# Two heads' scores in two 64-row tiles of TensorE's array, with k's parts moved in 16 transfers

## Chip, cores and metric

One core of one Trainium2 chip. The metric is the device time of the kernel in microseconds (us). The kernel before takes 301.35 us, the median of three runs (300.61 to 301.61).

## The reference, cut to what matters

A decoder layer over x of 8 batches x 256 tokens x 128 with a context of 8 x 512 x 128: self-attention with one score matrix, cross-attention with 16 heads of 8 elements, and 8 experts of which each token takes one, each followed by a layernorm. The change is in the cross-attention:

```python
q = (queries @ Wq + bq).reshape(B, L, H, E)     # L = 256, H = 16, E = 8
k = (keys @ Wk + bk).reshape(B, S, H, E)        # S = 512
v = (values @ Wv + bv).reshape(B, S, H, E)
scores = jnp.einsum('blhe,bshe->bhls', q, k)
A = jax.nn.softmax(scale * scores, axis=-1)
V = jnp.einsum('bhls,bshd->blhd', A, v)
```

## The kernel before, in words

The kernel is one program with five instruction streams (TensorE, ScalarE, VectorE, GpSimd, SyncE) that wait on semaphores. An opening prepares batches 0 and 1; `rounds` (L300) then runs rounds i = 0 to 8, and the experts follow. In round i, TensorE does the cross-attention of batch i (rounds 0 to 7) and, in between, small steps for its neighbours: the end of batch i-1 (y2, x2T, lg, ct), the projections of batch i+1 (q2, k2, v2) and the self-attention of batch i+2 (qk1, s1, p1T, v1, y1, x1T). The order is written by hand: `SLOTS` (L38) says after which of the 16 chunks a step stands, and `DVE_ORDER` (L50) gives VectorE's order.

A chunk c is a group g of four heads and a tile kt of 128 keys (g = c // 4, kt = c % 4). `scores` (L485) fills `psS[:, c % 2]`, 128 keys x 4 heads x 256 queries; ScalarE takes the exponential of it into `p2` (L553); `times_v` (L500) multiplies with v in four column tiles. TensorE's order in chunk c is scores(c+1), the small steps of the slot, times_v(c) (L511 to L522). In chunk 15, scores(i+1, 0) of the next batch comes first, and it waits for `kst_in` and `qst_in` of that batch (L489, L490). All small steps in the rounds are cut into four 32-column tiles too (`mm_columns`, L388, used for `beside_scores`, L398); only the opening, the last round and the experts use the whole array.

To keep precision with bf16 operands, q and k are each split into three bf16 pieces, high, middle and low. A score is the sum of eight products of pieces (`PIECES_OF_ROWS`, L21), laid along the contraction: 8 products x 8 elements x 2 heads (one head pair u of U = 8) = 128 rows. In `kst[:, p, u]` row 16n + 2e + half holds element e of head 2u + half of the n-th product's piece of k. `qst[:, p, half, u]` has the same rows, but a block of columns for each half, and in the block of one half the rows of the other are zero: GpSimd clears them once at the start (L843), and transfers write only the others. So one matmul with 512 columns gives both heads of the pair for 32 keys. Per chunk there are 2 head pairs x 4 column tiles = 8 matmuls.

The pieces get there by DMA. k2 is split by VectorE (L593, L595) and GpSimd (`pieces_of_k`, L785); SyncE's `move_k` (L321) waits for the last piece and issues 8 transfers of kst, each from 128 rows of `ksplit` with 1 KB to 16 rows of kst with 8 KB. `store_q` (L317) writes q's pieces to the DRAM tensor `q_parts` in one transfer, and `load_q` (L292) reads them back into qst in six, of 24, 24 and 16 rows for each half. In the rounds, SyncE's order is: rows of x, outputs to DRAM (L359) and back into oT (L366), store_q, move_k, load_q, the next context, x and background weights (L348 to L380). VectorE's steps k2 and q2 wait until the transfers of the batch before have landed (L617, L622). In the opening, move_k(-1) comes at L337 and store_q and load_q at L341 to L343; three of the six transfers are issued by ScalarE (L573), and both engines wait for the cleared qst (L342, L572).

Of the kernel before, what the change touches and what calls it, by code (L numbers as in the profile page):

```python
# [6 lines left out]
F32 = mybir.dt.float32  # L7
F32R = mybir.dt.float32r
BF16 = mybir.dt.bfloat16
# [6 lines left out]
P = 128  # L16
LN_EPS = 1e-5
H, E = 16, 8
G, J = 4, 4
NP = 3  # L20
PIECES_OF_ROWS = ((0, 0), (1, 0), (2, 0), (0, 1), (1, 1), (2, 1), (0, 2), (1, 2))  # L21
U = H // 2
# [155 lines left out]
def attention(nc, ctx, w, io):  # L178

    B, S, D = io["x"].shape  # L180
# [8 lines left out]
    def sb(name, shape, dt=F32):  # L189
        return ctx.enter_context(nc.sbuf_tensor(name, shape, dt))  # L190

    def sem(name):
        return w["whole"].enter_context(nc.semaphore(name))
# [21 lines left out]
    qsplit = sb("qsplit", [P, NP, S], BF16)  # L215
    ksplit = sb("ksplit", [P, NP, SC], BF16)
# [2 lines left out]
    sq = sb("sq", [P, S], BF16)  # L219
    sk = sb("sk", [P, SC], BF16)  # L220
    kst = sb("kst", [P, 2, U, SC], BF16)
    qst = sb("qst", [P, 2, 2, U, S], BF16)
    vaug = sb("vaug", [P, 2, KT, H, 32])
    NP2 = 4
    p2 = sb("p2", [P, NP2, J * S])
# [13 lines left out]
    half = sb("half", [P, QT])  # L239
    warm = sb("warm_exp", [P, 1])  # L240
    NE = w["next_slot"].shape[1]
    r = routing_buffers(sb, QT, NE)
    qd = nc.dram_tensor("q_parts", [NP, P, S], BF16).ap()
    step_of_numbers = sb("step_of_numbers", [P, QT, 4], I32)
    od = nc.dram_tensor("outputs_and_sums", [P, G, S], F32).ap()

    psS = ctx.enter_context(nc.psum_tensor("psS", [P, 2, J * S], F32))
    psO = ctx.enter_context(nc.psum_tensor("psO", [P, G, S], F32))
# [33 lines left out]
    worst_all = sb("worst_all", [1, 1])  # L282
    sq_ready, sk_ready = sem("sq_ready"), sem("sk_ready")
    heads_ready, vaug_cleared = sem("heads_ready"), sem("vaug_cleared")
    qd_in, kst_in, qst_in, qst_cleared = (sem(n) for n in ("qd_in", "kst_in", "qst_in", "qst_cleared"))
    ROWS = len(PIECES_OF_ROWS)
    QD_IN, QST_IN, KST_IN = 16, 6 * 16, ROWS * 16
    scores_done, probs_ready, pv_done, o_taken = (sem(n) for n in ("scores_done", "probs_ready", "pv_done", "o_taken"))

    block = w["block"]  # L290
# [1 line left out]
    def load_q(eng, i, q, halves):  # L292
        eng.wait_ge(qd_in, QD_IN * (i + 2))
        for first in range(0, ROWS, NP):
            n = min(NP, ROWS - first)
            for half in halves:
                eng.dma_start(qst[16 * first + half:16 * (first + n):2, q, half].rearrange("p u s -> p (u s)"),
                              qd[0:n].rearrange("n (e h u) s -> h (n e) (u s)", h=2, u=U)[half]).then_inc(qst_in, 16)

    def rounds(eng, one):  # L300

# [3 lines left out]
    @block.sync  # L305
    def _(sp):
        for dst, src in w["first_loads"]:
            sp.dma_start(dst, src).then_inc(w["first_in"], 16)
        load_x = lambda b: sp.dma_start(xTb[:, b % 2], io["xT"][:, bass.ds(b * S, S)]).then_inc(xT_in[b % 2], 16)
        load_rows = lambda b: sp.dma_start(xrow[:], x_t[bass.ds(b, 1)].rearrange("b p t d -> p (b t) d")).then_inc(xrow_in, 16)  # L310
        load_ctx = lambda b: sp.dma_start(ctxb[:], io["ctxT"][:, bass.ds(b * SC, SC)]).then_inc(ctx_in, 16)
        def load_next_x(i):
            if i + 4 < B:
                sp.wait_ge(*filled_by("v1", i))
                load_x(i + 4)

        def store_q(i):  # L317
            sp.wait_ge(qlow_ready, i + 2)
            sp.dma_start(qd.rearrange("n p s -> p n s"), qsplit[:]).then_inc(qd_in, 16)

        def move_k(i, q):  # L321
            sp.wait_ge(klow_ready, i + 2)
            for n, (_, piece) in enumerate(PIECES_OF_ROWS):
                sp.dma_start(kst[16 * n:16 * n + 16, q], ksplit[:, piece]).then_inc(kst_in, 16)

        def load_background():
            for dst, src in itertools.islice(background, 2):
                sp.dma_start(dst, src).then_inc(w["background_in"], 16)

        background = iter(w["background"])  # L330
        load_x(0)
        load_ctx(0)
        load_rows(0)
        load_x(1)
        sp.wait_ge(xb_ready, 1)
        load_rows(1)
        move_k(-1, 0)  # L337
        sp.wait_ge(*filled_by("v2", -1))
        load_ctx(1)
        load_next_x(-2)  # L340
        store_q(-1)  # L341
        sp.wait_ge(qst_cleared, 1)  # L342
        load_q(sp, -1, 0, (0,))  # L343
        sp.wait_ge(xb_ready, 2)
        load_rows(2)
        load_next_x(-1)

        def one(i, p, steps):  # L348
            if 0 < i + 3 < B:
                sp.wait_ge(xb_ready, i + 3)  # L350
                load_rows(i + 3)
            if i == B:
                sp.wait_ge(next_ready, 1)
                fill_up(sp, w, range(NE // 2), QT + 1, filled_up)
            if "attended" in steps:
                sp.wait_ge(o_taken, 2 * i)
                if i > 1:
                    sp.wait_ge(att_in, 32 * (i - 1))
                sp.dma_start(od, oS[:]).then_inc(o_out, 16)  # L359
            if "attended" in steps:  # L360
                sp.wait_ge(o_out, 16 * i)
                if i > 1:
                    sp.wait_ge(aT_ready, i - 1)
                for n in range(2):
                    rows = od.rearrange("(j r) g s -> r g j s", j=J)[E * n:E * n + E]
                    sp.dma_start(oT[:, n], rows.rearrange("e g j s -> (e g) j s")).then_inc(att_in, 16)  # L366
            if "k2" in steps:
                q = 1 - p
                sp.wait_ge(qst_in, QST_IN * (i + 1))
                store_q(i)  # L370
                if i >= 1:
                    sp.wait_ge(scores_done, CH * i)
                move_k(i, q)
                load_q(sp, i, q, (0, 1))
                sp.wait_ge(*filled_by("v2", i))
                if i + 2 < B:
                    load_ctx(i + 2)
                load_next_x(i)
                sp.wait_ge(w["empty_ready"], 2)
                load_background()  # L380
        rounds(sp, one)

    @block.tensor
    def _(pe):
        def mm_whole(out_, l, r, start=True, stop=True, **k):
            return nc.tensor.matmul(out_, l, r, start=start, stop=stop, **k)  # L386
# [98 lines left out]
        def scores(i, p, c):  # L485

            g, kt = c // KT, c % KT
            if c == 0:
                pe.wait_ge(kst_in, KST_IN * (i + 1))  # L489
                pe.wait_ge(qst_in, QST_IN * (i + 1))  # L490
            if c >= 2 or i > 0:
                pe.wait_ge(probs_ready, CH * i + c - 1)
            for jj in range(J // 2):
                u = J // 2 * g + jj
                for n in range(P // 32):
                    last = mm_whole(psS[32 * n:32 * n + 32, c % 2, jj * 2 * S:(jj + 1) * 2 * S],
                              kst[:, p, u, kt * P + 32 * n:kt * P + 32 * n + 32], qst[:, p, :, u, :], tile_position=(0, 32 * n))
            last.then_inc(scores_done, 1)

        def times_v(i, p, c):  # L500

            g, kt = c // KT, c % KT
            if c % 8 == 0 and (i > 0):
                pe.wait_ge(o_taken, 2 * i - 1 + c // 8)
            pe.wait_ge(probs_ready, CH * i + c + 1)
            for j in range(J):
                last = mm_whole(psO[32 * j:32 * j + 32, g, :], vaug[:, p, kt, G * g + j, :], p2[:, c % NP2, j * S:(j + 1) * S],
                          start=kt == 0, stop=kt == KT - 1, tile_position=(0, 32 * j), skip_group_check=True)
            last.then_inc(pv_done, 1)

# [20 lines left out]
    def _(act):  # L531
# [37 lines left out]
        exponentials(-2)  # L569
        projected(-1)  # L570
        exponentials(-1)
        act.wait_ge(qst_cleared, 1)  # L572
        load_q(act, -1, 0, (1,))  # L573
        rounds(act, one)
        act.wait_ge(next_ready, 1)
# [194 lines left out]
    def _(pool):  # L770
        Q = nc.gpsimd
# [68 lines left out]

        Q.memset(half[:], -0.5).then_inc(half_set, 1)

        Q.memset(qst[:].rearrange("p b h u s -> p (b h u s)").bitcast(F32), 0.0).then_inc(qst_cleared, 1)  # L843
        Q.memset(vaug[:, :, :, :, 2 * E:32], 0.0).then_inc(vaug_cleared, 1)
        Q.memset(vaug[:, :, :, :, E:2 * E], 1.0).then_inc(vaug_cleared, 1)
        Q.memset(w["empty"][:, 0:D], 0.0).then_inc(w["empty_ready"], 1)
# [20 lines left out]
def exact_attention(nc, ctx, w, io):  # L867


    B, S, D = io["x"].shape  # L870
# [12 lines left out]
    qsplit = sb("e_qsplit", [P, 2, S], F32R)  # L883
    ksplit = sb("e_ksplit", [P, 2, SC], F32R)
    kst = sb("e_kst", [P, G, SC], F32R)
    qst = sb("e_qst", [P, G, J, S], F32R)
    vaug = sb("e_vaug", [P, KT, H, 32])
    m2 = sb("e_maxima", [P, QT, J, G])
    msplit = sb("e_msplit", [H, 2, S], F32R)
    p2 = sb("e_p2", [P, 2, J * S])  # L890
# [15 lines left out]
    half = sb("e_half", [P, QT])  # L906
# [41 lines left out]
    block = w["block"]  # L948

    def rows_of(parts, j):  # L950
        return parts.rearrange("(e h g m) s -> h m e g s", h=2, e=E, g=G)[j % 2, j // 2]

    @block.sync
    def _(sp):
# [487 lines left out]
def _laid_out(x, ctx_1024, **inputs):  # L1442
# [4 lines left out]
    B, S, D = x.shape  # L1447
# [6 lines left out]
    out["gate_up"] = plain(gate_up.transpose(2, 0, 1))  # L1454
    out["down"] = plain(inputs["L0_ffn_down_w"].transpose(0, 2, 1))
    p = np.arange(P)
    half, element, pair = p // U % 2, p // H, p % U
    by_pair = (2 * pair + half) * E + element
    f32 = lambda *a: [x.astype(np.float32) for x in a]
    out["first_weights"] = np.concatenate(  # L1460
# [34 lines left out]
```

## Time and profile before

| | |
|---|---|
| median of 3 runs | 301.35 us |
| profiled execution, own time | 304.83 us |
| its span | 303.0 us |
| mean granted TensorE clock | 0.917 |
| busy: TensorE / VectorE / ScalarE / GpSimd | 251.1 / 171.0 / 169.9 / 120.0 us |
| DMA queue q1 (issued by SyncE) | 30.56 MB, 45.0% of 16 engines' span |
| longest chain, by engine | PE 51%, DMA 13%, issue 12%, POOL 10% |

The profile is one execution, recorded by the hardware. PE is TensorE's matmul, PEld its weight load, ACT ScalarE, DVE VectorE, POOL GpSimd, SP SyncE; "SPq" and "ACTq" are their queues, where issues of transfers are shown. A busy share over the whole span mixes stages: the opening (to about 34 us), the rounds (to about 210 us) and the last round with the experts after them. The chain follows back from the last instruction to what released each one. Matmuls overlap, so the distance of two starts says more than a duration.

### The profile page before, as it was taken

How to read it: one execution, taken by the hardware profiler on the slowest of the kernel's cores; microseconds unless marked ns; L12 is line 12 of the kernel's file. 1: busy time of each engine (PE TensorE's matmuls, PEld its weight loads, DVE VectorE, ACT ScalarE, POOL GpSimd, SP SyncE). 2: the span in 40 equal slices, each digit the busy share in tenths (PEclk: the TensorE clock that was granted, in tenths of full speed). 3: DMA queues.
4: the chain of work that ended last, by engine and by line, in shares of the span. 5: the costliest groups of instructions: out<-in, count | busy, mean ns of one | idle time of the engine just before them, and what ended most of it. 6: DMA issues, size and time to landing. Idle time of an engine off the chain costs nothing.

```text
span 303.0 us, 10386 instructions
## 1 busy us (share of the span) xinstructions
PE 251.1 (83%) x4101; PEld 165.2 (55%) x4102; DVE 171.0 (56%) x527; ACT 169.9 (56%) x250; POOL 120.0 (40%) x162
## 2 busy tenths in 40 slices
PE   0946699999999999999999999978312999999950
PEld 0634265476576576567566555334111578778740
DVE  0454344567848866866866855164561166776760
ACT  1410277887786787787778778975100245545420
POOL 9422350250381381371372261202120036767772
PEclk9985599999999999999999999999655599999995
DMA  7095438759767768768869586300901223000000
GB/s 219 21 133 113 94 79 132 229 150 137 244 157 145 228 165 145 236 153 135 250 147 147 170 173 117 109 16 14 225 11 40 63 64 83 26 18 29 23 19 6
DMA packets 33988, 35.31 MB, mean 117 GB/s; under 512 B 3969, under 2 KB 29316, under 8 KB 33936
## 3 DMA queue, kind: packets, MB, share of 16 engines
q1 hardware_dynamic: 30696, 30.56, 45.0%
q0 software_dynamic: 1248, 2.14, 2.7%
q10 hardware_dynamic: 1992, 1.90, 2.6%
q8 instruction: 35, 0.57, 0.9%
q14 instruction: 17, 0.14, 0.2%
HBM read 17.13 MB, written 9.52 MB: 88 GB/s over the span
## 4 chain that ended last, share of the span: by engine, by line
PE 51%; DMA 13%; issue 12%; POOL 10%; DVE 7%; ACT 3%; SPq 1%; ACTq 1%; POOLq 0%; DVEq 0%
PE psO L386 15%; PE psS L386 14%; PE psX L386 10%; PE psY L386 8%; POOL out L1366 8%; DMA oT<-outputs_and_sums 3%; DMA outputs_and_sums<-oS 3%; DMA slots<-x2s,slot 3%; ACT p L553 2%; DMA xTb<-xT 2%; DVE rden L712 2%; PE psG L1261 2%; DMA qst<-q_parts 1%; PE psU L1261 1%; DVE oS L612 1%
## 5 line engine op out<-in xcount | busy, mean ns | idle before, releaser
L553 ACT ACTIVATE p<-psS 128x1024 f32<-128x1024 f32 x128 | 127.1, 1024 | 47.8 <-PE psS L386 46.7
L386 PE MATMUL psO<-p,vaug 128*32 128x256 f32 x1024 | 80.3, 382 | 3.0 <-ACT p L553 1.8
L386 PE MATMUL psS<-qst,kst 128*32 128x512 bf16 x1024 | 80.2, 383 | 1.0 <-DMA qst<-q_parts 1.0
L386 PEld LDWEIGHTS psS<-qst,kst 128*32 128x32 bf16 x1024 | 31.6, 97 | 23.6 <-issue 1.9
L386 PEld LDWEIGHTS psO<-p,vaug 128*32 128x32 f32 x1024 | 29.5, 109 | 25.5 <-ACT p L553 13.1
L1366 POOL DMA_INDIRECT out<-y,xs x23 | 23.9, 1037 | 5.1 <-issue 5.1
L1231 DVE TENSOR_TENSOR hid<-silu,psU 128x352 f32<-128x352 f32 x23 | 12.0, 521 | 24.6 <-ACT silu L1333 24.6
L835 POOL DMA_INDIRECT slots<-x2s,slot x16 | 16.3, 1018 | 23.6 <-DVE slot L122 20.3
L1362 POOL TENSOR_TENSOR rstd<-ve,half 128x1 f32<-128x1 f32 x23 | 13.0, 566 | 29.2 <-DVE ve L1248 29.0
L1333 ACT ACTIVATE silu<-psG 128x352 f32<-128x352 f32 x23 | 10.7, 464 | 21.4 <-PE psU L1261 21.4
L1261 PE MATMUL psG<-gu,xsT 128*128 x46 | 19.7, 514 | 1.0 <-ACT xsT L1324 1.0
L1261 PE MATMUL psYs<-down_sb,hidT 128*128 x138 | 19.4, 276 | 1.3 <-ACT hidT L1340 1.3
L1261 PEld LDWEIGHTS psYs<-down_sb,hidT 128*128 128x128 f32 x138 | 17.3, 191 | 5.1 <-issue 4.9
L803 POOL TENSOR_TENSOR rstd<-ve,half 128x2 f32<-128x2 f32 x8 | 5.7, 708 | 33.5 <-DVE ve L608 33.5
L1261 PE MATMUL psU<-gu,xsT 128*128 x46 | 18.8, 492 | 0.0
L1340 ACT ACTIVATE hidT<-psH 128x384 f32<-128x384 f32 x23 | 11.3, 491 | 11.7 <-PE psH L1285 11.7
L712 DVE RECIPROCAL rden<-oT 128x256 f32<-128x256 f32 x7 | 12.2, 1748 | 8.6 <-DMA oT<-outputs_and_sums 8.5
L825 POOL TENSOR_TENSOR rstd<-ve,half 128x2 f32<-128x2 f32 x8 | 5.7, 716 | 26.0 <-DVE ve L608 26.0
L1269 PE MATMUL psXs<-first_weights_sb,xs 128*128 128x128 f32 x23 | 6.8, 294 | 9.9 <-DMA xs<-slots 9.9
L1324 ACT ACTIVATE xsT<-psXs 128x128 f32<-128x128 f32 x23 | 6.3, 272 | 14.6 <-PE psXs L1269 14.6
L645 DVE TENSOR_REDUCE negmax<-psY 128x2 f32<-128x512 f32 x8 | 5.5, 689 | 15.8 <-PE psY L386 15.8
L386 PE MATMUL psY<-xTb,first_weights_sb 128*32 128x256 f32 (+1 forms) x100 | 8.3, 391 | 6.9 <-DMA xTb<-xT 6.9
(164 smaller groups left out, 417.4 us busy)
## 6 DMA issues: line engine op xcount, KB each, us to landing
kst<-ksplit SPq DMA_DIRECT2D x64, 128.0 KB, 4.6
outputs_and_sums<-oS SPq DMA_DIRECT2D x7, 512.0 KB, 2.6
qst<-q_parts SPq DMA_DIRECT2D x30, 96.0 KB
gu<-gate_up SPq DMA_DIRECT2D x8, 352.0 KB, 4.5
ctxb<-ctxT SPq DMA_DIRECT2D x8, 256.0 KB, 3.6
oT<-outputs_and_sums SPq DMA_DIRECT2D x14, 128.0 KB
q_parts<-qsplit SPq DMA_DIRECT2D x8, 192.0 KB
xs<-slots SPq DMA_DIRECT2D x23, 66.0 KB, 1.9
```

The costliest lines, as they stand in the source:

```text
L386: return nc.tensor.matmul(out_, l, r, start=start, stop=stop, **k)
L553: nc.scalar.activation(p2[:, c % NP2, :], psS[:, c % 2, :], ACT.Exp, scale=SCALE, bias=-CEILING).then_inc(probs_ready, 1)
L712: V.reciprocal(rden[:], oT[:, 1]).then_inc(rden_ready, 1)
L835: Q.indirect_dma_start(out=w["slots"], out_offset=bass.IndirectOffsetOnAxis(ap=r["slot"][:, n:n + 1], axis=0), in_=x2s[:, n, :], in_offset ...
L1231: V.tensor_tensor(hid[:, s % 2, 0:F], silu[:, s % 2, :], psU[:, s % 2, 0:F], ALU.mult).then_inc(hid_ready, 1)
L1261: return nc.tensor.matmul(out_, l, r, start=start, stop=stop)
L1269: nc.tensor.transpose(psX[:, 0:P], xs[:, s, 0:D], w["ident"]).then_inc(xT_done, 1)
L1324: nc.scalar.activation(xsT[:, s % 2, :], psX[:, 0:P], ACT.Identity).then_inc(xT_taken, 1)
L1333: nc.scalar.activation(silu[:, s % 2, :], psG[:, s % 2, 0:F], ACT.Silu).then_inc(silu_ready, 1)
L1340: nc.scalar.activation(hidT[:, (s - 1) % 2].rearrange("p n t -> p (n t)"), psH[:, 0:FC * P], ACT.Identity).then_inc(hT_taken, 1)
L1362: Q.tensor_tensor(rstd3[:, q:q + 1], ve3[:, q:q + 1], half3[:], ALU.pow).then_inc(rstd3_ready, 1)
L1366: Q.indirect_dma_start(out=out, out_offset=bass.IndirectOffsetOnAxis(ap=xs[:, s - 1, D:D + 1].bitcast(U32), axis=0), in_=y3[:, s - 1, :], ...
```

## The change

The rows of the contraction are sorted by half: rows 0 to 63 hold the first head of each pair (row 8n + e), rows 64 to 127 the second. qst loses its second block of columns, the zeros and the clearing of them. A score matmul takes 64 rows, 128 keys and 256 queries; per chunk there are 2 pairs x 2 halves = 4, at tile positions (0, 0) and (64, 0), and the two halves write to different banks of psS. The order of the heads in a chunk's psS and p2 changes with it, and times_v reads the slices in the new order. move_k issues 16 transfers, each from 64 rows of ksplit to 8 rows of kst, store_q two, of 64 rows each; load_q as many as before. Columns of the weights of q and k are permuted on the host, and `rows_of` of the exact path follows.

```diff
-    qst = sb("qst", [P, 2, 2, U, S], BF16)
+    qst = sb("qst", [P, 2, U, S], BF16)
...
-    qd = nc.dram_tensor("q_parts", [NP, P, S], BF16).ap()
+    qd = nc.dram_tensor("q_parts", [2, NP, P // 2, S], BF16).ap()
...
-    ROWS = len(PIECES_OF_ROWS)
-    QD_IN, QST_IN, KST_IN = 16, 6 * 16, ROWS * 16
+    ROWS, HALF = len(PIECES_OF_ROWS), P // 2
+    QD_IN, QST_IN, KST_IN = 2 * 16, 6 * 16, 2 * ROWS * 16
...
             for half in halves:
-                eng.dma_start(qst[16 * first + half:16 * (first + n):2, q, half].rearrange("p u s -> p (u s)"),
-                              qd[0:n].rearrange("n (e h u) s -> h (n e) (u s)", h=2, u=U)[half]).then_inc(qst_in, 16)
+                rows = HALF * half + E * first
+                eng.dma_start(qst[rows:rows + E * n, q].rearrange("p u s -> p (u s)"),
+                              qd[half, 0:n].rearrange("n (e u) s -> (n e) (u s)", u=U)).then_inc(qst_in, 16)
...
             sp.wait_ge(qlow_ready, i + 2)
-            sp.dma_start(qd.rearrange("n p s -> p n s"), qsplit[:]).then_inc(qd_in, 16)
+            for half in range(2):
+                sp.dma_start(qd[half].rearrange("n p s -> p n s"), qsplit[HALF * half:HALF * half + HALF]).then_inc(qd_in, 16)
...
             for n, (_, piece) in enumerate(PIECES_OF_ROWS):
-                sp.dma_start(kst[16 * n:16 * n + 16, q], ksplit[:, piece]).then_inc(kst_in, 16)
+                for half in range(2):
+                    rows = HALF * half + E * n
+                    sp.dma_start(kst[rows:rows + E, q], ksplit[HALF * half:HALF * half + HALF, piece]).then_inc(kst_in, 16)
...
-        sp.wait_ge(qst_cleared, 1)
         load_q(sp, -1, 0, (0,))
...
-                for n in range(P // 32):
-                    last = mm_whole(psS[32 * n:32 * n + 32, c % 2, jj * 2 * S:(jj + 1) * 2 * S],
-                              kst[:, p, u, kt * P + 32 * n:kt * P + 32 * n + 32], qst[:, p, :, u, :], tile_position=(0, 32 * n))
+                for half in range(2):
+                    rows, block_ = slice(HALF * half, HALF * half + HALF), J // 2 * half + jj
+                    last = mm_whole(psS[:, c % 2, block_ * S:(block_ + 1) * S],
+                                    kst[rows, p, u, kt * P:(kt + 1) * P], qst[rows, p, u, :], tile_position=(HALF * half, 0))
...
-                last = mm_whole(psO[32 * j:32 * j + 32, g, :], vaug[:, p, kt, G * g + j, :], p2[:, c % NP2, j * S:(j + 1) * S],
+                last = mm_whole(psO[32 * j:32 * j + 32, g, :], vaug[:, p, kt, G * g + j, :], p2[:, c % NP2, (j % 2 * 2 + j // 2) * S:(j % 2 * 2 + j // 2 + 1) * S],
...
-        act.wait_ge(qst_cleared, 1)
         load_q(act, -1, 0, (1,))
...
-        Q.memset(qst[:].rearrange("p b h u s -> p (b h u s)").bitcast(F32), 0.0).then_inc(qst_cleared, 1)
...
-        return parts.rearrange("(e h g m) s -> h m e g s", h=2, e=E, g=G)[j % 2, j // 2]
+        return parts.rearrange("(h e g m) s -> h m e g s", h=2, e=E, g=G)[j % 2, j // 2]
...
-    half, element, pair = p // U % 2, p // H, p % U
+    half, element, pair = p // (P // 2), p // U % E, p % U
```

## Rows read from the trace of the kernel before

**Rows 1.** Windows from:to: us, busy (count) per engine, PEclk, DMA share, GB/s.

```profile
124.40:146.70 22.30, 22.26 (x516) 14.90 (x512) 16.01 (x46) 17.54 (x23) 9.57 (x14) 1.00 0.75 171
169.00:190.00 21.00, 19.70 (x408) 11.06 (x400) 13.30 (x34) 16.34 (x17) 7.42 (x10) 1.00 0.66 143
190.00:209.00 19.00, 16.49 (x316) 8.16 (x316) 6.91 (x21) 15.21 (x17) 2.93 (x4) 1.00 0.15 51
```

**Rows 2.** Costliest groups, the exponentials: busy us, mean ns, idle before.

```profile
L553 ACT ACTIVATE p<-psS 128x1024 f32<-128x1024 f32 x128 | 127.1, 1024 | 47.8 <-PE psS L386 46.7
```

**Rows 3.** Timeline of TensorE, ends of rounds 3 and 4: start, us, instructions.

```profile
124.39 0.61 PE L386 MATMUL psS<-qst,kst 128*32 128x512 bf16 x8
124.82 0.62 PE L386 MATMUL psY<-first_weights_sb,x 128*32 128x128 f32 x16
125.26 0.61 PE L386 MATMUL psO<-p,vaug 128*32 128x256 f32 x8
125.69 0.61 PE L386 MATMUL psS<-qst,kst 128*32 128x512 bf16 x8
126.12 0.61 PE L386 MATMUL psY<-x1T,weights_sb 128*32 128x256 f32 x8
126.55 1.04 PE L386 MATMUL psX<-ctxb,weights_sb 128*32 128x512 f32 x8
...
146.66 0.61 PE L386 MATMUL psS<-qst,kst 128*32 128x512 bf16 x8
```

**Rows 4.** Timeline of SyncE's queue in the same round: start, us, issues.

```profile
129.29 1.69 SPq L366 DMA_DIRECT2D oT<-outputs_and_sums  x2
131.06 0.54 SPq L319 DMA_DIRECT2D q_parts<-qsplit  x1
131.70 6.45 SPq L324 DMA_DIRECT2D kst<-ksplit  x8
138.20 4.91 SPq L297 DMA_DIRECT2D qst<-q_parts  x6
```

**Rows 5.** Windows, columns as in rows 1, around the end of qst.

```profile
142.00:143.00 1.00, 1.00 (x27) 0.69 (x20) 0.87 (x4) 0.71 (x2) 0.00 (x0) 1.00 0.51 172
143.00:144.00 1.00, 0.98 (x34) 0.67 (x24) 0.69 (x4) 1.00 (x2) 0.52 (x1) 1.00 0.17 53
```

**Rows 6.** Timeline of GpSimd in the opening.

```profile
0.76 3.51 POOL L843 MEMSET qst<- 128x4096 f32 x1
```

**Rows 7.** Timeline of SyncE's queue in the opening.

```profile
14.04 5.24 SPq L324 DMA_DIRECT2D kst<-ksplit  x8
...
25.27 0.39 SPq L319 DMA_DIRECT2D q_parts<-qsplit  x1
```

**Rows 8.** DMA queues, and all issues of ScalarE: count, KB, us to landing.

```profile
q1 hardware_dynamic: 30696, 30.56, 45.0%
...
q10 hardware_dynamic: 1992, 1.90, 2.6%
...
slots<-empty ACTq DMA_DIRECT2D x4, 198.0 KB, 5.0
weights_sb<-weights ACTq DMA_DIRECT2D x1, 615.5 KB, 4.7
...
bias_rows_sb<-bias_rows ACTq DMA_DIRECT2D x1, 192.0 KB, 6.0
qst<-q_parts ACTq DMA_DIRECT2D x2, 96.0 KB
...
qst<-q_parts ACTq DMA_DIRECT2D x1, 64.0 KB
```

**Rows 9.** Windows of the opening, columns as in rows 1.

```profile
21.00:22.00 1.00, 0.39 (x2) 0.23 (x2) 0.42 (x1) 0.00 (x0) 0.87 (x2) 0.50 1.18 121
...
24.00:25.00 1.00, 0.91 (x5) 0.92 (x5) 0.03 (x1) 0.00 (x0) 0.82 (x2) 0.50 0.85 268
```

**Rows 10.** Timeline of TensorE at the head of round 0: k2.

```profile
36.25 1.69 PE L386 MATMUL psX<-ctxb,weights_sb 128*32 128x512 f32 x8
```

More of the change, by code:

```diff
@@ L284, in attention @@
     heads_ready, vaug_cleared = sem("heads_ready"), sem("vaug_cleared")
-    qd_in, kst_in, qst_in, qst_cleared = (sem(n) for n in ("qd_in", "kst_in", "qst_in", "qst_cleared"))
-    ROWS = len(PIECES_OF_ROWS)
-    QD_IN, QST_IN, KST_IN = 16, 6 * 16, ROWS * 16
+    qd_in, kst_in, qst_in = (sem(n) for n in ("qd_in", "kst_in", "qst_in"))
+    ROWS, HALF = len(PIECES_OF_ROWS), P // 2
+    QD_IN, QST_IN, KST_IN = 2 * 16, 6 * 16, 2 * ROWS * 16
     scores_done, probs_ready, pv_done, o_taken = (sem(n) for n in ("scores_done", "probs_ready", "pv_done", "o_taken"))
```

## Prediction, made before the changed kernel was run

> **What bounds the kernel now.** I read the busy times of whole rounds first, then one round in order of time on TensorE and on SyncE, then the DMA queues, and last the opening, where the same transfers run almost alone.
>
> Between scores(i, 0) at 124.39 and scores(i+1, 0) at 146.66 lies one round, 22.27 us. TensorE is busy in 22.26 of 22.3 us of it [rows 1]; ScalarE has 17.54, VectorE 16.01. So six of the eight rounds, the 0th to the 5th, are bound by TensorE. Round 6 takes 21.0 and round 7 19.0 us, where TensorE has 19.70 and 16.49 and ScalarE's 16 exponentials of 1.02 us fill most of the rest [rows 1, 2]. The starts in TensorE's timeline show the pace [rows 3]: eight score matmuls take 0.43 us (124.39 to 124.82), and times_v 0.43 too (125.26 to 125.69). The scores are thus 16 x 0.43 = 6.9 us of a round. A view of TensorE alone says: halve them and win.
>
> The other thing to see is a loop that almost fills the round. q2 and k2 are computed at 126.12 and 126.55 for the next batch [rows 3]; their pieces are split by VectorE and GpSimd; SyncE finishes oT's issues at 130.98, issues q_parts at 131.06, eight transfers of kst from 131.70 to 138.15 and six of qst from 138.20 to 143.11 [rows 4]. The DMA engines' share falls from 0.51 to 0.17 after 143 [rows 5], so I take qst as landed near 143.9. scores(i+1, 0) waits for exactly these at 146.66. The slack is 2.7 us out of 22.3: small for a change that touches these transfers.
>
> **The change, part by part.**
>
> *Scores.* Per chunk, eight matmuls with 512 columns become four with 256, two at a time in disjoint row halves. If two row tiles run beside each other as four column tiles do now, a chunk takes 0.22 in place of 0.43 us and a round loses 16 x 0.215 = 3.4 us of TensorE. The ends of this price are 0 (the tiles take turns: four times 256 columns is the 1024 of now) and 3.4. Psum blocks of the two halves are in different banks, and the rotated slices of p2 in times_v move no work. I take 3.4, but it only counts as long as TensorE is what ends last.
>
> *Switching tile shape.* Every step in a round now uses the 128 x 32 form; after the change each chunk goes to 64 rows and back. No row shows a switch without an idle gap beside it. From below it is nothing; from above, both sides of the scores expose the tail of a group: 0.61 us from first start to last end against a pace of 0.43 [rows 3], 0.18, twice per chunk, 5.8 us a round. The forecast takes the exposed cost as nothing, because TensorE then waits for DMA anyway; its cover is that wait, and without it the 5.8 are the third rival. The Trainium skill (TensorEngine Tiling (Array Packing), Key Properties) says that a change of tiling mode drains TensorE; by that rule the upper end is the right one, and no run so far shows it.
>
> *The memset* of qst takes 3.51 us from 0.76 on [rows 6], and what waits for it stands behind q_parts, which goes out at 25.27 [rows 7]: nothing, with 21 us of cover. *q_parts* in two issues: 0.37 to 0.55 us more on SyncE ahead of kst, 0.5 taken in a round; in the opening it is before a longer wait, 0.1. *qst*: as many transfers, rows and bytes; rows now lie side by side. Nothing either way. The rearranged weights and the rows of the exact path: nothing, that path isn't run.
>
> *kst in 16 transfers.* Same 1 KB rows, same 1 MB, but a transfer writes 8 rows in place of 16. This is the step that I think decides. How many of the 16 DMA engines does a transfer use? The queue counts answer for another shape [rows 8]. ScalarE's queue q10 has nine transfers: weights and bias with 128 rows each, four of slots with 3 x 128, and qst with 24, 24 and 16 rows, together 128 + 128 + 1536 + 64 = 1856 data packets. The page counts 1992, so 136 are left for completions. With one for each engine used, nine transfers on 16 would leave 144; 7 x 16 + 2 x 12 gives 136 exactly. So the 24-row transfers ran on 12 engines, a divisor of their rows, and 8 rows can be expected on 8. The Trainium skill (DMA: Bandwidth & Descriptors, "Why a DMA increments its semaphore by 16 and not by 1") has this as a rule: the largest count up to 16 that divides the slowest dimension of both sides; the packet count agrees, and for 8 rows from 64 it gives 8.
>
> What half the engines cost: in the opening, kst runs nearly alone, at 121 GB/s and a DMA share of 1.18, and makes way for faster transfers in the slice from 24 on [rows 9]. 1.05 MB at that rate are 8.7 us, from about 15.5 to 24.2. That is 7.5 GB/s for each engine. On 8 engines of the same pace it is 60 GB/s and 17.4 us, +8.7. The ends: +0 if the 8 engines go twice as fast (they can: 268 GB/s right afterwards, 17 for each [rows 9]), +8.7 if they keep their pace. I take +8.7: engines at a share over 1 that move little are held up at the written rows, and with half the rows each has as many neighbours as before. The Trainium skill (SBUF — State Buffer, Door 1) gives a reason: four neighbouring partitions share one of 16 ports, which together carry 435 GB/s. By an estimate from it 16 rows reach four ports and 109 GB/s, near the 121 seen, and 8 rows two ports and 54, which makes kst 19 us, two more than in my sum.
>
> *SyncE's issues*: 16 in place of 8. An issue costs 0.65 us now (5.24/8 in the opening, [rows 7]); half size between 0.35, as the short ones, and 0.65. At most 10.4 us, which is below 17.4, so SyncE is hidden behind the engines.
>
> **Sum.** For a full round: +8.7 (kst) +0.5 (second q_parts) -2.7 (slack used up) -0.4 (two score chunks ahead of q2 are 0.2 shorter) = 6.1. TensorE then stands idle for about 22.3 - 3.4 = 18.9 of work against 28.4, nine us. In the opening, after such gaps, the granted clock is 0.50, which is 1.2 GHz [rows 9]; k2 takes 1.69 us in the head of round 0 against 1.04 at full clock [rows 3, 10]. Between the wait and the end of k2 lie 2.6 us of such work, all in the loop: 0 to +2.6, and I take 1.3. So +7.4 a round, 29.7 us.
> - opening: kst +8.7, less about 1.5 by which it lay ahead of q_parts (24.2 against 25.27, and the x and ctx loads behind it): +7.2
> - round 0, clock low before and after: 8.7 + 0.1 - 2.7 - 0.2 = +5.9
> - rounds 1 to 5: 5 x 7.4 = +37.0
> - round 6, which was 1.3 us shorter [rows 1] and comes to the same 29.7: +8.7
> - round 7 moves no k and is ScalarE's: +0.3 for a slow start
> Sum +59.1 on the profiled execution, whose own time, 304.83, is 3.5 above the median of 301.35. On the median: 360 us.
>
> **Rivals.**
> 1. *The transfers aren't slower* (faster, 12%). Two transfers write to different halves of the partitions, so if engines run ahead of each other, 8 of them may carry the 120 GB/s that 16 do, or all 16 are used. For: 17 GB/s an engine is possible [rows 9]. Against: consecutive transfers go to different rows now as well and gain nothing by it. Then the loop takes 19.5 (124.39 to 143.9) + 0.5 - 0.4 = 19.6, plus some 0.4 of waking, about 20; TensorE needs 18.9, ScalarE 17.5 with stalls. Seven rounds to about 20: 6 x 2.2 + 0.9, round 7 -0.6: 301.35 - 14.7 = 287. It decides as soon as kst takes under 8.7 + 2.3 = 11 us, 95 GB/s.
> 2. *Partly slower* (10%): at 80 GB/s kst takes 13.1, +4.4: 4.4 + 0.5 - 2.7 - 0.4 + 1 for the clock = 2.8 a round, seven rounds 19.6 and the opening 3: 324. From 308 to 338.
> 3. *TensorE pays for the switches* (6%), transfers as now: 22.3 - 3.4 + 5.8 = 24.7, +2.4 in six rounds and +1 in two: 318. If the issues of SyncE cost 0.65 each, the loop is 19.6 + 4 = 23.6 and is below that.
> 4. The change doesn't do what it says: row tiles take turns, transfers as now: TensorE as before, 301 (3%).
>
> My forecast, kst at about 60 GB/s, has 69%, its own range 338 to 376: at 67 GB/s it is 8 x 1.8 = 14 us less and without the clock's share 6 less, and with the port figure or the switches partly exposed some 12 more. The 80% range has to hold this and most of rivals 2 and 3: 308 to 376. A difference under 0.3% can't be told from none by measuring this kernel. From the cases: faster 0.12 (rival 1), same 0.03 (rival 4), slower 0.85 (the rest).
>
> **What would show it.** kst from its first packets to its last 17 us, at 60 GB/s and half the DMA share; the packets of SyncE's queue q1, 30696 now [rows 8], at 30824 (128 kst transfers with 8 completions are as many as 64 with 16, and eight more of q_parts bring 128) and not at 31848; "PE psS waits for DMA qst" seven times, 8 to 10 us each; TensorE's clock at 0.5 at the head of each round; score chunks 0.22 us apart inside it; rounds near 30 us. The forecast is wrong if kst's stretch stays under 11 us: then rounds are at 20 us or, with gaps round each score chunk, at 24 to 25.

## The result, and the profile after

The changed kernel takes 358.44 us (median of 4 runs, 355.93 to 360.82) against 301.26 of the kernel before: a ratio of 1.186, interval 1.180 to 1.191. The forecast was 360. The profiled execution took 355.93, 2.5 under its median, where the one before stood 3.6 over its own, so the two traces lie 51.1 us apart and the medians 57.2. Ratios leave out executions in a slower state, medians do not.

The page of the profile after: busy times, two DMA queues, the chain by engine, and two groups.

```profile
PE 260.5 (74%) x3590; PEld 138.7 (39%) x3590; DVE 171.8 (49%) x527; ACT 169.8 (48%) x250; POOL 116.3 (33%) x161
...
q1 hardware_dynamic: 30824, 30.56, 41.6%
q10 hardware_dynamic: 1992, 1.90, 2.2%
...
SPq 24%; DMA 23%; PE 21%; issue 17%; POOL 8%; DVE 5%; ACT 0%; ACTq 0%; POOLq 0%; DVEq 0%
...
L557 ACT ACTIVATE p<-psS 128x1024 f32<-128x1024 f32 x128 | 127.0, 1023 | 101.1 <-PE psS L389 98.8
...
L389 PE MATMUL psS<-qst,kst 64*128 64x256 bf16 x512 | 53.3, 289 | 43.5 <-issue 37.0
```

q1 has the 30824 packets worked out ahead, so a transfer of 8 rows runs on 8 engines. ScalarE's wait for scores doubled (46.7 in [rows 2], now 98.8), and the score matmuls themselves stand idle 43.5 us. The view of waits of TensorE:

```profile
PE psS L389 <- issue: 37.0, 7, 8.7
...
PE psS L389 <- DMA qst<-q_parts: 6.5, 1, 6.5
```

"issue" says that the profile names no releaser. The instruction is the first score matmul of the next round each time, which waits for qst and kst; the last event of qst's semaphore stands 0.09 us ahead of it in each round. The seven waits are 5.9, 4.3, 6.3, 8.7, 2.9, 1.8 and 7.2 us. Rounds 0 to 6 start at 38.91, 68.39, 96.55, 128.03, 161.54, 189.59 and 215.43, round 7 at 243.53: 29.5, 28.2, 31.5, 33.5, 28.1, 25.8 and 28.1 us, for 22.2 to 23.2 before, and 20.6 in round 6 (168.94 to 189.50). The longest, round 3, on SyncE's queue:

```profile
135.98 1.25 SPq L369 DMA_DIRECT2D oT<-outputs_and_sums  x2
137.31 1.30 SPq L321 DMA_DIRECT2D q_parts<-qsplit  x2
138.70 10.56 SPq L328 DMA_DIRECT2D kst<-ksplit  x16
149.31 2.60 SPq L298 DMA_DIRECT2D qst<-q_parts  x6
```

Windows of this round (columns as in [rows 1]):

```profile
144.00:146.00 2.00, 2.00 (x58) 1.32 (x52) 1.33 (x6) 1.72 (x2) 0.08 (x1) 1.00 0.59 76
...
158.00:160.00 2.00, 0.00 (x0) 0.00 (x0) 0.00 (x0) 0.00 (x0) 0.00 (x0) 0.50 1.07 200
```

And its chain in order of time (start, us, what):

```profile
131.30 4.66 DMA outputs_and_sums<-oS
...
138.70 0.67 SPq L328
...
148.00 0.61 SPq L328
148.61 0.04 issue
148.66 8.80 DMA kst<-ksplit
157.46 4.09 issue
161.54 0.58 PE psS L389 x3
```

This accounts for the whole 11.2 us by which this round is longer than the one of [rows 3, 4]. Measured from scores(i, 0), oT's issues start at +7.95 in place of +4.90, and kst's at +10.67 in place of +7.31: +3.4 ahead of kst. From kst's first issue to scores(i+1, 0) it was 14.96 and is 22.84: +7.9. Within that, an issue costs 0.61 to 0.67 us although it moves 64 KB in place of 128. While they go out, the DMA engines move 76 GB/s at a share of 0.59, and kst lands 8.8 us after the start of its last issue, 18.8 after that of its first. The 4.09 us behind that have no releaser in the profile; qst and the loads issued up to then stand behind kst on the same engines, and they run at 200 GB/s.

The opening, on SyncE's queue and in two windows:

```profile
13.94 10.63 SPq L328 DMA_DIRECT2D kst<-ksplit  x16
...
25.65 1.31 SPq L321 DMA_DIRECT2D q_parts<-qsplit  x2
```

```profile
22.00:23.00 1.00, 0.65 (x2) 0.00 (x0) 0.31 (x1) 0.00 (x0) 0.00 (x0) 0.50 0.56 67
24.00:25.00 1.00, 1.00 (x6) 1.00 (x6) 0.10 (x2) 0.00 (x0) 0.92 (x3) 0.50 0.56 66
```

A share of 0.56 and 67 GB/s, for 1.18 and 121 in [rows 9]: half the engines at their old pace. scores(0, 0) starts at 38.91, 5.2 later than before.

### The profile page after: what moved, and what is told of

It reads as the page before. It is cut to its first block, busy times and chain, and to the rows that moved or that the text cites. A ratio compares the mean times of both kernels' runs of the same rounds, so it can differ in the third digit from the quotient of the medians.

```text
span 354.1 us, 9432 instructions
## 1 busy us (share of the span) xinstructions
PE 260.5 (74%) x3590; PEld 138.7 (39%) x3590; DVE 171.8 (49%) x527; ACT 169.8 (48%) x250; POOL 116.3 (33%) x161
## 3 DMA queue, kind: packets, MB, share of 16 engines
q1 hardware_dynamic: 30824, 30.56, 41.6%
## 4 chain that ended last, share of the span: by engine, by line
SPq 24%; DMA 23%; PE 21%; issue 17%; POOL 8%; DVE 5%; ACT 0%; ACTq 0%; POOLq 0%; DVEq 0%
SPq L328 16%; DMA kst<-ksplit 11%; PE psX L389 6%; POOL out L1368 5%; PE psO L389 5%; PE psY L389 5%; PE psS L389 4%; DMA outputs_and_sums<-oS 4%; SPq L1350 3%; SPq L1353 2%; DMA q_parts<-qsplit 2%; DMA slots<-x2s,slot 2%; DMA xTb<-xT 2%; DMA qst<-q_parts 1%; DMA ctxb<-ctxT 1%
## 5 line engine op out<-in xcount | busy, mean ns | idle before, releaser
L557 ACT ACTIVATE p<-psS 128x1024 f32<-128x1024 f32 x128 | 127.0, 1023 | 101.1 <-PE psS L389 98.8
L389 PE MATMUL psO<-p,vaug 128*32 128x256 f32 x1024 | 84.5, 404 | 2.2 <-ACT p L557 2.1
L389 PE MATMUL psS<-qst,kst 64*128 64x256 bf16 x512 | 53.3, 289 | 43.5 <-issue 37.0
L389 PEld LDWEIGHTS psS<-qst,kst 64*128 64x128 bf16 x512 | 15.3, 96 | 99.9 <-issue 90.0
L389 PEld LDWEIGHTS psO<-p,vaug 128*32 128x32 f32 x1024 | 27.2, 114 | 22.5 <-issue 13.2
L784 POOL CAST qsplit<-qrest 128x256 bf16<-128x256 f32 x8 | 3.2, 396 | 61.2 <-DVE qrest L598 61.2
L743 DVE COPY x1T<-psY 128x256 f32<-128x256 f32 x7 | 3.0, 425 | 35.6 <-PE psY L389 34.8
L1263 PE MATMUL psG<-gu,xsT 128*128 x46 | 18.4, 483 | 1.4 <-ACT xsT L1326 1.4
L1263 PE MATMUL psU<-gu,xsT 128*128 x46 | 18.0, 474 | 0.0
L615 DVE COPY oS<-psO 128x512 f32<-128x512 f32 x16 | 11.0, 689 | 10.5 <-PE psO L389 10.4
```

The costliest lines, as they stand in the source:

```text
L557: nc.scalar.activation(p2[:, c % NP2, :], psS[:, c % 2, :], ACT.Exp, scale=SCALE, bias=-CEILING).then_inc(probs_ready, 1)
L615: V.tensor_copy(oS[:, 2 * half:2 * half + 2], psO[:, 2 * half:2 * half + 2]).then_inc(o_taken, 1)
L1263: return nc.tensor.matmul(out_, l, r, start=start, stop=stop)
```

## The experiments

Everything so far fits the prediction's story of slow engines. It fits another one as well: 16 issues of 0.65 us each would hold the loop up alone. Ratios are to the kernel before, run beside each of them at about 303 us.

**kst_only_8_rows**: the kernel before, with nothing of the change but k's transfers.

```diff
-                sp.dma_start(kst[16 * n:16 * n + 16, q], ksplit[:, piece])
+                for part in range(2):
+                    rows = 16 * n + 8 * part
+                    sp.dma_start(kst[rows:rows + 8, q], ksplit[64 * part:64 * part + 64, piece])
```

> The kernel before, scores with zeroed blocks and four column tiles as they were, but kst moved in 16 transfers of 8 rows. Theory (8 rows run on 8 of the 16 DMA engines and the issues cost 0.61 us each whatever the size, TensorE gains nothing): the whole loss comes with this edit, 350 to 362 us, kst alone in the opening at 67 to 70 GB/s. Rival (part of the loss comes from TensorE's new tile shape or from q's transfers): 325 to 345 us.

347.86 us (346.48 to 356.64), ratio 1.142 (1.133 to 1.151): 44.5 of the 57 us, somewhat under the expected range. In the opening kst moves at the same 67 GB/s:

```profile
20.00:21.00 1.00, 0.00 (x0) 0.00 (x0) 0.93 (x3) 0.00 (x0) 0.72 (x1) 1.00 0.57 67
...
53.00:54.00 1.00, 0.74 (x16) 0.14 (x8) 0.00 (x0) 1.00 (x2) 0.00 (x0) 1.00 0.50 103
```

The second row, from round 0, shows that the same transfers can also go at 103 GB/s, which is about the pace of their issues (64 KB per 0.65 us). So most of the loss lies in k's transfers, and TensorE's new form isn't needed for it.

**kst_16_engines_16_transfers**: the kernel before, with as many issues as after the change, but each into 16 rows (from every second row of the source).

```diff
-                sp.dma_start(kst[16 * n:16 * n + 16, q], ksplit[:, piece])
+                for part in range(2):
+                    sp.dma_start(kst[16 * n:16 * n + 16, q, part:U:2], ksplit[part:P:2, piece])
```

> The kernel before with kst in 16 transfers of 64 rows each to 16 rows of kst (every second head pair), so that the number of issues and the size are those of the change, but 16 rows can use 16 engines. Theory (engines decide): DMA runs at 120 GB/s again; SyncE issues for 10.4 us instead of 6.4, so the loop takes about 23.5 us in place of 22.3 and the kernel 305 to 312 us. Rival (the number of transfers decides): 345 to 360 us, with kst at 67 to 70 GB/s in the opening.

339.56 us, ratio 1.115 (1.107 to 1.123). My theory fell here: all 16 engines are used (q1 has 31720 packets, 1024 more than before: 64 further completions of 16), and 36 us of the loss remain. SyncE's queue in the round from 61.16 to 88.56, a window of the opening, and the queue's line of the page:

```profile
68.13 1.25 SPq L367 DMA_DIRECT2D oT<-outputs_and_sums  x2
69.48 0.53 SPq L319 DMA_DIRECT2D q_parts<-qsplit  x1
70.11 12.33 SPq L325 DMA_DIRECT2D kst<-ksplit  x16
82.49 4.32 SPq L297 DMA_DIRECT2D qst<-q_parts  x6
```

```profile
20.00:21.00 1.00, 0.00 (x0) 0.00 (x0) 0.93 (x5) 0.00 (x0) 0.33 (x1) 1.00 0.31 85
...
q1 hardware_dynamic: 31720, 30.57, 30.9%
```

The DMA share is 0.31: the engines are waiting for issues, and in the opening kst lands 2.4 us after the start of its last issue, where it is 8.3 in the changed kernel. The round is 27.4, 5.1 over the 22.3 of [rows 3]: kst's first issue at +8.95 for +7.31 (+1.6), its issues 12.33 for 6.45 (+5.9), qst's 4.32 for 4.91 (-0.6), and the slack after qst's last issue 1.75 for 3.55 (-1.8).

**rows_8_apart**: the changed kernel with its 64-row score tiles, but the rows of kst and qst ordered so that one transfer serves both halves. A transfer of kst writes 16 rows, 8 apart, so there are 8 again; qst takes 8 transfers of 16 rows, q_parts one.

```diff
-                for half in range(2):
-                    rows = HALF * half + E * n
-                    sp.dma_start(kst[rows:rows + E, q], ksplit[HALF * half:HALF * half + HALF, piece])
+                sp.dma_start(kst[n:P:ROWS, q], ksplit[:, piece])
```

> The changed kernel with the rows of the contraction in another order, 64 x half + 8 x element + product, so that one transfer again fills 16 rows (8 apart) and kst takes 8 transfers, qst 8 of 16 rows, q_parts one. The scores keep their two 64-row tiles. Theory: DMA is no longer what ends the round; TensorE is, with scores and times_v at 0.89 us a chunk where the kernel before has 0.87, so rounds of 22.5 to 23 us and 300 to 305 us in all. Rival (two row tiles are worth 0.21 us a chunk): rounds near 20 us and 283 to 292 us. If neighbouring rows share a way into memory, kst in the opening is faster than the 121 GB/s of before, up to 240; if engines are the limit it stays at 121.

304.19 us (12 runs), ratio 1.002 (0.999 to 1.006): the whole loss is gone, and there is no gain. A window of the opening, kst's issues, and the pace of TensorE inside a round:

```profile
16.00:17.00 1.00, 0.18 (x1) 0.21 (x2) 0.68 (x2) 0.00 (x0) 0.00 (x0) 1.00 0.79 211
```

```profile
13.73 5.20 SPq L323 DMA_DIRECT2D kst<-ksplit  x8
```

```profile
84.01 0.39 PE L384 MATMUL psS<-qst,kst 64*128 64x256 bf16 x4
84.33 0.64 PE L384 MATMUL psO<-p,vaug 128*32 128x256 f32 x8
84.91 0.39 PE L384 MATMUL psS<-qst,kst 64*128 64x256 bf16 x4
```

kst moves at 211 GB/s into rows 8 apart, against 121 into neighbouring ones, with the same engines, issues and bytes. The scores take 0.32 (0.43 before) and times_v 0.57 (0.43 before): together 0.89 a chunk where [rows 3] have 0.87. What row tiles save, the switch to them and back takes again.

**rows_8_apart_8_engines**: the same, with kst in 16 transfers of 8 rows, 8 apart, so on 8 engines.

```diff
-                sp.dma_start(kst[n:P:ROWS, q], ksplit[:, piece])
+                for half in range(2):
+                    sp.dma_start(kst[HALF * half + n:HALF * half + HALF:ROWS, q],
+                                 ksplit[HALF * half:HALF * half + HALF, piece])
```

> The kernel rows_8_apart with kst in 16 transfers of 8 rows that are 8 apart. Theory A (each of the 8 engines has a pace of its own): 67 to 70 GB/s in the opening as in the changed kernel, 345 to 360 us. Theory B (engines that write neighbouring rows hold each other up): rows 8 apart have fewer neighbours, 110 to 140 GB/s with the same 8 engines, and 305 to 320 us, as SyncE's 16 issues of 0.65 us still stand in the loop.

335.57 us, ratio 1.102 (1.092 to 1.111): between the totals of the two theories, and 105 GB/s is near theory B's 110 to 140 and far from theory A's 70. A window and the issues in the opening:

```profile
20.00:21.00 1.00, 0.00 (x0) 0.00 (x0) 0.89 (x4) 0.37 (x1) 0.63 (x1) 1.00 0.35 105
```

```profile
13.81 10.36 SPq L324 DMA_DIRECT2D kst<-ksplit  x16
```

Eight engines carry 105 GB/s here, which is about what SyncE can issue (64 KB per 0.65 us is 101). So the count of engines doesn't set the 67 GB/s of the opening; neighbouring written rows do. And 16 issues in place of 8 cost 31 us though the engines follow them.

**scores_twice**: rows_8_apart with every score matmul issued twice. The second pass only repeats the first, to price TensorE.

```diff
-            for jj in range(J // 2):
+            for jj in (0, 1, 0, 1):
```

> rows_8_apart with each score matmul issued twice (the second result overwrites the first with the same values), so that a chunk has twice the row-tile work and as many switches of tile shape. Theory (two row tiles run beside each other at 0.21 us a chunk, and 0.24 of the 0.89 us are the two switches): scores to the next step 0.53 to 0.54 us in place of 0.32, and 325 to 332 us in all. Rival (no cost of switching, the row tiles are just slower, 0.32 us a chunk): scores take 0.64 us, and the kernel 340 us or more.

321.80 us, ratio 1.061 (1.055 to 1.066), a little under the range. TensorE's timeline:

```profile
90.12 0.61 PE L384 MATMUL psS<-qst,kst 64*128 64x256 bf16 x8
90.66 0.64 PE L384 MATMUL psO<-p,vaug 128*32 128x256 f32 x8
```

0.54 in place of 0.32: one more set of scores costs 0.22, half of the 0.43 of before. The row tiles do run side by side. So the score chunk of 0.32 is 0.22 of work and 0.10 to 0.11 of switch, and times_v's 0.57 is 0.43 and 0.14.

**kst_8_rows_q_parts_twice**: kst_only_8_rows with q_parts in two transfers of 64 rows as well.

> kst_only_8_rows with q_parts also written in two transfers of 64 rows, as in the change. Theory (each further issue costs 0.61 to 0.65 us of SyncE's time in the loop): seven rounds longer by 0.65 us, 350 to 355 us. Rival (the 10 us between kst_only_8_rows and the changed kernel are TensorE's): no change, 346 to 349 us.

350.08 us (345.74 to 354.90), ratio 1.143 (1.136 to 1.150), against 1.142 (1.133 to 1.151) without: no difference can be told. The step from 1.143 to the 1.186 of the whole change isn't explained by it.

The last three ask whether the saving can be had by switching less often. **scores_in_pairs** is rows_8_apart with the scores of two chunks together and times_v up to a chunk later, so 8 pairs of switches in place of 16; **before_in_pairs** is that order in the kernel before; **late_pairs** is rows_8_apart with pairs only in chunks 8 to 13.

```diff
-            for c in range(CH):
+            for c in range(0, CH, 2):
...
+                    if c + 2 < CH:
+                        scores(i, p, c + 2)
...
-                    times_v(i, p, c)
+                    for done in range(max(0, c - 1), c + 1 if c + 2 < CH else CH):
+                        times_v(i, p, done)
```

> rows_8_apart with TensorE's order changed: scores of two chunks one after the other, then the small steps of both slots, then times_v of two chunks, one chunk later than before, so a round has 8 pairs of switches in place of 16. Theory: TensorE loses 8 x 0.24 = 1.9 us a round, rounds of 20.5 to 21.5 us, 288 to 296 us in all. Rival (switching costs nothing, or the exponentials stall on the new order): 300 to 306 us.

308.14 us, ratio 1.016 (1.011 to 1.021): missed by 12 us or more, and above the rival's range as well. Two lines of TensorE's timeline with the idle time ahead of them:

```profile
93.04 0.64 PE L384 MATMUL psY<-weights_sb,aT 128*32 128x128 f32 x16 [1.00 <-DVE v L635]
...
103.07 0.40 PE L384 MATMUL psS<-qst,kst 64*128 64x256 bf16 x4 [1.35 <-DMA qst<-q_parts]
```

TensorE has less to do (20.03 busy of the 22 us from 80 on, 21.30 in before_in_pairs) but waits for VectorE and for qst, and rounds 1 to 5 take 22.9 to 24.5.

> The kernel before with the order of scores_in_pairs and nothing else. It never changes tile shape, so by the theory the order alone brings nothing: 299 to 304 us. Rival (the new order helps by itself, as the exponentials run further ahead): 295 us or less.

309.71 us, ratio 1.021 (1.016 to 1.025), above the expected range: this order costs the kernel before 6.5 us. With it, row tiles and column tiles can't be told apart (1.6 us between them, and the intervals overlap).

> rows_8_apart with the paired order only in chunks 8 to 13, where few small steps wait for VectorE: three blocks of scores fewer, so 3 x 0.23 = 0.7 us of TensorE less in each round. If these stretches are still bound by TensorE: 0.7 x 7 = 5 us less than rows_8_apart, 297 to 300 us, and the first kernel below the one before. Rival (as in scores_in_pairs, the exponentials and VectorE's steps take back what the switches give): 303 to 307 us.

304.61 us, ratio 1.001 (0.996 to 1.006): the theory missed, the rival was right. No version is faster than the kernel before by more than the measurement can tell.

## Why the prediction was right, and where it was not

**What held.** The loop from q2 and k2 over the pieces to qst and kst as the new bound; the 8 engines, by an exact count; half the DMA share, and 67 GB/s where 60 was forecast. That the written rows and not the engines set this rate in the opening held too. The Trainium skill (SBUF — State Buffer, Door 1) lets one estimate rates from the ports that the written rows reach: 54 GB/s for 8 neighbouring rows, 109 for 16, 218 for 16 rows 8 apart and 109 for 8 rows 8 apart. Measured were 67, 121, 211 and 105. The trace agrees with the order, and is above the estimate for neighbouring rows; the 105 is also what the issues allow.

The time held, in part by luck. The sum was made for the profiled execution, and there it said +59.1 where +51.1 was measured; the medians lie 57.2 apart, because the profiled execution before stood over its median and the one after under it. And several terms were wrong in ways that offset each other.

**What failed** is the step "At most 10.4 us, which is below 17.4, so SyncE is hidden behind the engines", and with it rival 3's remark that the loop with full issue costs is 23.6. In the changed kernel the step is true of the opening and of four of seven rounds, where kst lands 8.0 to 9.0 us after the start of its last issue, as forecast; in the other three it is 3.0 to 5.7. But the issues are no small cost that the slow engines cover: the 16 issues alone, with the engines idle two thirds of the time, make rounds of 27.4 and a loss of 36 us. So kst's +8.7 a round was the right size for a wrong reason in part: with faster rows more than half of the loss stays.

The 23.6 missed several things. The issues took 12.33 and not 10.4, since some of them are much longer than 0.65 (+1.9). kst's first issue came 1.6 later, and not by the clock, which is at full at the head of this round: od (outputs_and_sums, the outputs on their way through DRAM) is issued at +2.27 as before, but from there to oT's issues it is 4.7 us for 2.6, less 0.4 by which oT's issues were shorter. And qst had not landed near 143.9, as read from the DMA share: the last event of its semaphore in that round is at 145.03, so the loop was 20.6 and the slack 1.6 us, not 2.7 (+1.1). 23.6 + 1.9 + 1.6 + 1.1 = 28.2; qst's shorter issues and its quicker landing take back 0.9, and the measured loop is 27.3.

The ladder: 16 issues 31 to 36 us; 8 neighbouring rows on 8 engines in place of 16 on 16 another 8 (339.56 to 347.86, intervals apart); the rest of the change 0.044 of the ratio, some 13 more.

**The terms.** Opening +7.2 forecast, +5.2 measured. Round 0 +5.9 and +6.3. Rounds 1 to 5 +37.0 (29.7 each) and +35.0, but from 25.8 to 33.5 each. Round 6 +8.7 and +7.5. q_parts' second issue 0.5 and 0.76 (1.30 for 0.54). Round 7 and the experts' part were put at +0.3; from round 7's start to the end it is 2.9 us shorter in this execution, and the cause stays open. qst was put at nothing, but its six issues take 2.6 to 4.0 us in the rounds where they took 4.3 to 5.8. TensorE was to stand idle some nine us before each scores(i+1, 0); the seven waits are 1.8 to 8.7 and 5.3 on average, since the rest of a round, put at 18.9, takes 24.6 on average in rounds 1 to 5. The clock's +1.3 has its rows at the heads of rounds 1 to 4 and 7, here of round 2; round 5, behind a wait of 2.9 us, and round 6, behind one of 1.8, start at full clock:

```profile
97.00:98.00 1.00, 1.00 (x22) 0.85 (x24) 0.00 (x0) 0.80 (x1) 0.00 (x0) 0.50 0.71 237
...
189.60:191.60 2.00, 2.00 (x40) 1.08 (x44) 0.97 (x2) 1.27 (x2) 0.00 (x0) 1.00 1.11 335
```

```profile
100.35 1.93 PE L389 MATMUL psX<-ctxb,weights_sb 128*32 128x512 f32 x8
```

The granted clock is 0.50 (1.2 GHz) after the gap of 4.3 us, and k2 takes 1.93 for 1.04 in [rows 3]. Up to od's issue this costs 1.0 us: it comes 3.26 after scores(i, 0) in rounds 1 to 4, 2.19 in rounds 5 and 6, and mostly 2.27 before. Not foreseen was the longer way of od to DRAM: at the median 3.7 us to landing where it was 2.6, up to 5.0 (before up to 3.5). It sits in the loop, as the 4.66 of round 3's chain: of the 3.4 us by which kst's first issue is later there, 1.0 is the clock, 2.0 this way, 0.8 the second q_parts, less 0.4 of oT's issues. Its cause is not shown: in rounds 1 and 5 all that SyncE had issued earlier had landed, and rows_8_apart, where kst is fast, has 3.7 to 4.8 in five of seven rounds.

**TensorE.** The saving was taken as 3.4 a round and the switches as nothing, between 0 and 5.8, under the cover of the waits. Measured, they are 0.24 to 0.25 a chunk, 3.9 a round: TensorE gains nothing even when the cover is gone, as rows_8_apart shows. The score chunks forecast at 0.22 us apart are 0.32. The Trainium skill (TensorEngine Tiling (Array Packing), Key Properties) says that changing the tiling mode drains TensorE. The runs agree that a switch costs, but two thirds of the upper end worked out from the exposed tails.

**Open.** Inside the rounds the 8-row transfers go at about 70 or, keeping up with the issues, at about 100 GB/s, with the same code; that goes with the uneven rounds, and what picks the rate was not found. Nor was what adds 0.043 of the ratio, some 13 us, between kst_8_rows_q_parts_twice and the whole change. Reordered rows of qst and the 64-row scores are what remains between them. The profiled executions say where part of it lies: the seven rounds are 204.6 us in the changed kernel and 193.2 in kst_only_8_rows, and the times from the start of kst's last issue to its landing add up to 46.7 and 34.2. So the slow rate came in more of the rounds; why is open.

## What to carry to other kernels

Price a change of transfers in three currencies and take the largest: issues on the queue, rows that are written at once, engines used. Here halving the size of a transfer took nothing off its 0.65 us on SyncE, and a layout that asks for more, narrower transfers cost a round 5 us in a loop that had 1.6 to spare. A smaller tile form that is left and entered again for every chunk has to save more than two switches, here 0.24 us, and the rest of the loop has to be able to follow: with half as many switches TensorE got ahead, and VectorE and the transfers did not.

## What the runs showed of the hardware

- An issue on SyncE of a transfer between SBUF rows mostly took 0.57 to 0.67 us, with 64 KB (64 pieces of 1 KB) as with 128 KB; single ones in the rounds took up to 2.1.
- The rate of such transfers depends on where the written rows lie more than on how many engines carry them: 67 GB/s (8 neighbours, 8 engines), 121 (16 neighbours, 16), at least 105 (8 rows 8 apart, 8 engines) and 211 (16 rows 8 apart, 16 engines). These are from the opening; inside the rounds 8 neighbouring rows also went at 103. The spread layout nearly doubles the rate of the kernel before, and rows_8_apart is no faster for it: TensorE fills its rounds, and qst lands behind kst, 0.1 to 2.1 us ahead of the scores.
- A pair of switches between the forms 128 x 32 and 64 x 128 costs 0.24 us at full clock, and two 64-row tiles of 256 columns run side by side at 0.22 for four matmuls.
